# Embedding transposes of a token stage, moved from the first gap of a turn to its end

### What is the reference?

```python
h = 0
for i in range(4):                                    # adaptive embedding
    e = emb[i][clip(x - l, 0, r - l - 1)] @ proj[i].T
    h = h + where((x >= l) & (x < r), e, 0)
h = h * 16
n = layernorm(h)
q, k, v = n @ Wq.T, n @ Wk.T, n @ Wv.T                # 8 heads of 32
q, k = [exp(y), exp(-y)] of (q @ fmq_w.T + fmq_b), of (k @ fmk_w.T + fmk_b)
o = chunked linear attention(q, k, v)                 # causal, with a running state
h = h + (o * rsqrt(mean(o * o) + eps) * rms_w) @ Wo.T
n = layernorm(h)                                      # quarter e uses 256 >> e columns
h = h + softmax attention(q, k, v of n) @ o_w.T + o_b
```

### Which lines change?

The transposes of the embeddings (TensorE), their rounded copies (ScalarE) and their remainders (VectorE) leave the place behind the first chunk's scores, where turn n did them for block n+2. They are now done for block n+3 at the end of turn n, behind the last chunk's step and ahead of the second query or key product of block n-1. Block 2 is done before the first turn, and the rotation of the three buffers follows the new order.

```diff
         def bank_order(n):
...
-            if far:
-                order += [("emb_t", n + 2, k) for k in range(3)]
             if new:
                 order += [("feature", n + 1, 0)]
...
             if old:
-                order += [("qk", n - 1, j) for j in QK[(n - 1) % E]]
+                order += [("qk", n - 1, QK[(n - 1) % E][0])]
+            if n + 3 < BLOCKS:
+                order += [("emb_t", n + 3, k) for k in range(3)]
+            if old:
+                order += [("qk", n - 1, j) for j in QK[(n - 1) % E][1:]]
                 order += [("v2", n - 1, half) for half in range(2)]
...
-        first_order += [("x1_t", 1, k) for k in range(KD)]
+        first_order += [("emb_t", 2, k) for k in range(3)] + [("x1_t", 1, k) for k in range(KD)]
...
                     if now:
                         chunk_scores(n, 0)
-                    if far:
-                        embeddings(n + 2)
                     if new:
                         feature(n + 1, 0)
...
                     if now:
                         chunk_tokens(n, 3)
+                    if n + 3 < BLOCKS:
+                        embeddings(n + 3)
                     if old:
                         for j in QK[(n - 1) % E][1:]:
                             queries_keys(n - 1, j)
...
                 attn_values(0)
+                embeddings(2)
                 first_normed(1)
...
                     if now:
                         keys(n, 0)
-                    if far:
-                        embeddings(n + 2)
...
                     if now:
                         by_token(n, 3)
+                    if n + 3 < BLOCKS:
+                        embeddings(n + 3)
                     if old:
                         queries_keys(n - 1, QK[(n - 1) % E][1:])
...
                     if now:
                         scores(n, 0)
-                    if far:
-                        embeddings(n + 2)
                     if old:
                         rms()
...
                     if now:
                         squares(n, 3)
+                    if n + 3 < BLOCKS:
+                        embeddings(n + 3)
                     if old:
                         queries_keys(n - 1, QK[(n - 1) % E][1:])
                         values(n - 1)
...
                 moments_out(False, True)
+                embeddings(2)
                 first_normed(1)
```

### What does the profiler show before the change?

How to read it: one execution, slowest core, us unless ns; L and a number is a source line. 1 busy time by engine, 2 the same in 40 slices (tenths; PEclk the granted TensorE clock), 3 DMA queues, 4 the chain that set the end, 5 groups by cost and what they waited for, 6 DMA issues and landing times.

```text
span 1692.8 us, 33662 instructions
## 1 busy us (share of the span) xinstructions
PE 1563.5 (92%) x13184; PEld 1036.8 (61%) x13184; DVE 1227.3 (72%) x2891; ACT 902.3 (53%) x1778; POOL 1016.4 (60%) x562
## 2 busy tenths in 40 slices
PE   2589999999999999985799999999999999999997
PEld 2578888888888888764355555555555555555432
DVE  3467877778877877765788888778886888878830
ACT  2345555555554545532046666666665666656664
POOL 6744444544454400110348988888787887886986
PEclk9699999999999999986579999999998999989999
DMA  4313333233333322223818658476675575857443
GB/s 88 34 24 89 77 82 68 56 84 80 81 76 84 80 64 64 76 71 106 199 32 193 130 119 182 109 171 135 137 170 111 128 165 131 194 108 173 94 88 69
DMA packets 102668, 178.65 MB, mean 106 GB/s; under 512 B 29084, under 2 KB 63952, under 8 KB 91600
## 3 DMA queue, kind: packets, MB, share of 16 engines
q0 software_dynamic: 17712, 73.03, 23.7%
q1 hardware_dynamic: 83264, 102.66, 23.0%
q10 hardware_dynamic: 1536, 0.82, 0.3%
HBM read 66.37 MB, written 47.97 MB: 68 GB/s over the span
## 4 chain that ended last, share of the span: by engine, by line
PE 48%; DVE 3%; ACT 1%; DMA 0%; issue 0%; POOLq 0%; ACTq 0%; DVEq 0%
PE ab L1431 16%; PE ab L1377 14%; PE ab L1346 13%; DVE part_max L1580 2%; PE ab L1405 2%; PE ab L1389 2%; PE ab L1360 1%; ACT probs L1504 1%; DMA qs<-scr_lo 0%; PE ab L1353 0%; DVE res L1617 0%; POOLq L1221 0%; ACTq L1512 0%; DVE wide L1596 0%; DVE inv_rows L1602 0%
## 5 line engine op out<-in xcount | busy, mean ns | idle before, releaser
L1580 DVE TENSOR_REDUCE part_max<-ab 128x1 f32<-128x512 f32 x960 | 594.7, 682 | 133.0 <-PE ab L1346 131.1
L1504 ACT ACTIVATE probs<-ab 128x512 f32<-128x512 f32 x960 | 499.6, 602 | 292.2 <-PE ab L1431 288.2
L1554 POOL TENSOR_TENSOR prob_sum<-prob_sum,probs 128x2048 f32<-128x2048 f32 x118 | 549.4, 4656 | 54.0 <-ACT probs L1504 31.7
L1346 PE MATMUL ab<-ks,qs 96*128 96x512 f32 x960 | 406.3, 436 | 14.8 <-DMA qs<-scr_lo 12.7
L1431 PE MATMUL ab<-qs,ks 98*128 98x512 f32 x960 | 407.7, 431 | 5.0 <-ACT probs L1504 5.0
L128 POOL DMA_INDIRECT emb<-in_emb,idx_blk x256 | 250.7, 979 | 251.2 <-PE tb L446 151.4
L1431 PEld LDWEIGHTS ab<-qs,ks 98*128 98x128 f32 x960 | 182.9, 192 | 226.5 <-ACT probs L1504 119.2
L1377 PE MATMUL ab<-probs,vs 128*32 128x512 f32 x1920 | 259.1, 612 | 0.0
L1346 PEld LDWEIGHTS ab<-ks,qs 96*128 96x128 f32 x960 | 192.4, 201 | 76.1 <-DVE part_max L1580 30.3
L380 POOL TENSOR_SCALAR resid<-h,res_scale,shift 128x256 f32<-128x256 f32 x64 | 50.2, 795 | 215.9 <-DVE shift L876 215.9
L1554 POOL TENSOR_TENSOR prob_sum<-probs 128x2048 f32<-128x2048 f32 x15 | 68.6, 4576 | 70.7 <-ACT probs L1504 70.4
(11 more groups left out here) (183 smaller groups left out, 2567.4 us busy)
## 6 DMA issues: line engine op xcount, KB each, us to landing
probs<-probs POOLq DMA_DIRECT2D x59, 1024.0 KB, 7.1
ks<-scr_hi SPq DMA_DIRECT2D x70, 256.0 KB, 6.1
scr_hi<-hi SPq DMA_DIRECT2D x52, 256.0 KB, 3.4
scr_lo<-lo SPq DMA_DIRECT2D x52, 256.0 KB, 3.1
ks<-scr_lo SPq DMA_DIRECT2D x35, 256.0 KB, 6.4
vs<-scr_v SPq DMA_DIRECT2D x35, 256.0 KB, 7.7
scr_v<-v SPq DMA_DIRECT2D x16, 512.0 KB, 4.5
qs<-scr_hi SPq DMA_DIRECT2D x112, 64.0 KB, 7.4
```

Source lines behind the costliest of these rows:

```text
L1346: pe.matmul(max_bank[i % 3][:, :], qs[g % 3][0:ROWS, qt * P:qt * P + P], ks[slot[load_of[g][qt // QB]]][0:ROWS, j * 512:j * 512 + 512], st ...
L1504: act.activation(probs[:, kt % RING, j * 512:j * 512 + 512], score_bank[i % 3][:, :], ACT.Exp, scale=SCALE).then_inc(sem("unit_emptied"), 1)
L1554: pool.tensor_tensor(acc, other, probs[:, kt % RING, :], ALU.add)\
L1580: dve.tensor_reduce(part_max[:, r % 2, qt, j:j + 1], max_bank[i % 3][:, :], AX.X, ALU.max)\
```

### How long did it take before?

| what | value |
|---|---|
| time, median of 3 runs | 1685.83 us (1684.85 to 1686.02) |
| profiled execution, its own time | 1694.56 us |
| its span | 1692.8 us |
| TensorE matmuls busy, whole span | 1563.5 us (92%) |
| VectorE, ScalarE, GpSimd busy, whole span | 1227.3, 902.3, 1016.4 us |
| 60 to 700 us: TensorE, VectorE, ScalarE, GpSimd busy | 611.87, 480.43, 335.00, 272.71 us |
| 60 to 700 us: granted TensorE clock | 0.97 of full speed |

### What was expected?

TensorE was taken to set the pace in the token stage, busy 611.87 of 640 us. The terms 37 + 1 - 24 gave 14 us more, so 1700 us, with a range of 1690 to 1706.

### What happened to the run time?

The kernel now needs 1.1% more time.

The changed kernel took 1703.08 us (median of 4 runs, 1701.60 to 1706.34) where the kernel before took 1685.34 us in the same comparison (1683.55 to 1686.02). The ratio is 1.0109 with a 95% interval of 1.0093 to 1.0125: slower by 17.7 us. The profiled execution of the changed kernel took 1701.6 us, its span is 1699.5 us.

What follows compares the result with a forecast made beforehand.

Steps and rivals of the forecast that it cites:

- three terms: Token stage: 37 us more at twelve ends, 1 us more without an older block, 24 us less at fourteen starts.
- Start of a turn: Without the transposes the feature product starts at once: 1.69 us less per turn, about 24 us in fourteen turns.
- End of a turn: Next query or key product waits for the first embedding tile's buffer: 3.1 us later, about 37 us in twelve turns.
- What follows behind that product: End of a turn: copies, four normalizations and transposes follow in the old order, so the turn ends 3.1 us later.
- The turn without an older block (turn 0): End of that turn: it pays only for the transposes, about 1 us.
- The way to the other side: Turn ends: evictions hide, about 1.04 us added in thirteen turns, 24 us saved at starts: about 1676 us; faster 0.09.
- the first of these terms: Start of a turn: 1.69 us less in each of fourteen turns, about 24 us.
- the rival for the end: Experiments' theory: ScalarE's three copies, 1.66 us, ahead of the last roundings and normalization set the turn's end; no chance given.

Runs made afterwards that it cites:

- the work left out: Changed kernel without transposes, copies and remainders of the embeddings of blocks 3 to 15 (products use block 2's): 1668.08 us, ratio 0.9876.

### Why was the prediction right?

The main cause: the moved transposes landed where the three rotating PSUM buffers were all needed, so that TensorE waited for VectorE to empty them in twelve turns: 10.5 us for the first tile's buffer and 6.3 us for the first query product's. With VectorE's sum of squares of the last chunk put behind the embeddings' remainders and the third tile given a buffer of its own, which takes away no work and both of these waits, the kernel took 1686.30 us against 1686.9 before the change and 1703.08 with it. The ends of the turns were then still 22.0 us longer than before, mostly by the transposes themselves; the shorter starts pay for that.

The forecast was 1700 us, 14 us slower, from three terms.

- Start of a turn, forecast 24 us less over fourteen turns. Measured from the timelines: 25.9 us less. With the embeddings left out of the end the starts kept this length, so the gain was real.
- End of a turn, forecast 3.1 us more in each of twelve turns, 37 us. Measured: 3.26 us, 39.1 us in all. The mechanism was also the one named: the third tile waits for the first query product's buffer (0.61 us), VectorE does the sum of squares ahead of the embeddings' remainders, and the second product waits for the first of these (0.88 us). Putting the squares behind them took 11.7 us off the ends; together with a buffer of its own for the third tile 17.1 us.
- What follows behind that product was forecast to move as a whole. It did: 4.40 us from that product to the next block's transposes, 4.37 before.
- The first turns were mis-sized. The turn without an older block (turn 0) was to cost 1 us, and nothing was set down for doing block 2 ahead of the first turn. The two cost 2.4 and 3.5 us. Ahead of the first turn a tile waits 2.5 us for a buffer that ScalarE still has to copy out. This wait takes the place of one for the normalization, which was 2.1 us in the kernel before; from the begin of the transposes to those of the normalized block it takes 4.90 us. At the end of the turn without an older block ScalarE's copies delay the normalization: without them that end fell from 6.24 to 3.83 us. The 5 us above the forecast 1 are the most of what the sum of 14 us lacks against 19.2 us in the token stage (17.7 us in the timed runs).
- The way to the other side, evictions hidden behind TensorE's work, was put at 1676 us. With the buffer waits taken away the kernel ended at 1686, even with before. The transposes had been priced at 1.04 us, which is the row of eight of them; all twelve in one piece take 1.47 us. The first turns' cost was not in it, and waits for the remainders of queries and keys grew from 4.8 us before to 10.0.

That the first of these terms came so near was luck in part. It was read from a row that begins at 299.74 us and holds eight of the twelve transposes, because the view that it is from cuts off the first four. With an earlier begin, the trace of the kernel before shows all twelve:

```profile
299.25 1.53 PE L446 MATMUL tb<-ident,emb 128*128 128x128 f32 x12
```

From there to the feature product at 301.43 it is 2.18 us, not 1.69, and over the fourteen turns these stretches sum to 33 us. The assumption that the next product wins all of it by starting at once was too good: 25.9 us came back, 1.9 in the ordinary turn. Where the other 7 us went was not taken apart.

ScalarE was the rival for the end, since in the kernel before it goes from the roundings into the normalization with hardly a gap. Leaving its copies out changed nothing (1703.54 us; ends 117.02 against 117.01 us): it only waited longer, 3.24 us in one turn, for the delayed product.

The Trainium skill, Perfetto Trace Analysis, section Optimization Strategy, says that the same gap repeating on the engine that should be saturated can mean that there is too little PSUM for the next tile. This trace agrees in part: two waits, 10.5 and 6.3 us in all, come twelve times each. The further buffer removed the second; the first went with the reordering on VectorE alone, without more PSUM. The Trainium skill, TensorE: Matmul & The Clock Gate, section Architectural detail, calls VectorE's queue strictly first in, first out. The trace agrees: the remainder started at 391.46 us, behind squares that ended at 391.42, though its input had been copied about 1 us earlier.

### What carries over to other kernels?

When work moves to another place in a software pipeline, count the uses of a rotating buffer there and ask of each when its previous use is emptied, in the queue order of the engine that empties it. A transpose of 1.5 us on TensorE cost 3.3 us here, where its eviction stands behind unrelated work on VectorE. Before moving work out of a place for a short wait, look for an idle buffer and for work in the evicting queue that nobody waits for: here the squares, which the next turn needs and this one does not. Such a swap has a price of its own: other remainders, which VectorE then reached later than TensorE needed them, were waited for instead, 5.4 us in place of 2.1 with the swap alone and 10.0 with the further buffer too.

### What did the runs show that was not expected?

The time behind the token stage scatters from execution to execution, although nothing was changed there: from the begin of the last turn to the end of the span it took 960.3 us before, 947.7 us after, 949.5 with the squares moved, 954.0 without the copies, 954.8 with the further buffer and 954.5 with the work left out. That is why the two profiled spans differ by 6.7 us only (1692.8 and 1699.5) while the token stage differs by 19.2 us. The marks inside the turns repeat far better: the start of turn 10 was 9.09 to 9.11 us in the changed kernel and in all four made from it, and the middles of turns 0 to 13 sum to between 361.0 and 361.2 us.

The traces show where the scatter lies. The windows view from the begin of the last turn to the end, before and after, and a stretch of the kernel before:

```profile
732.50:1692.80 960.30, 907.59 (x4944) 474.27 (x4942) 702.30 (x1402) 539.19 (x1084) 698.69 (x228) 0.93 0.59 131
751.80:1699.50 947.70, 895.55 (x4944) 468.32 (x4942) 701.24 (x1402) 538.06 (x1084) 698.66 (x228) 0.94 0.60 133
```

```profile
1250.00:1278.50 28.50, 28.50 (x156) 15.25 (x156) 23.59 (x47) 17.95 (x37) 22.70 (x9) 1.00 0.68 147
1278.60:1292.00 13.40, 13.40 (x42) 7.47 (x41) 6.77 (x15) 4.85 (x9) 11.56 (x4) 0.50 0.39 79
```

Of the 12.6 us between the two stretches 12.0 are TensorE's busy time, for the same 4944 matmuls; its idle time is 52.7 and 52.1 us. In all six traces this idle time lies between 51.2 and 53.6 us and the busy time between 895.6 and 907.6. The granted clock of the two was 0.93 and 0.94. In the kernel before it fell to 0.50, the lower of its two levels (1.2 GHz), for 13.4 us from 1278.6 us on, though TensorE had been busy for all of the 28.5 us ahead of that at a granted clock of 1.00; in the changed kernel it stood at 1.00 from 882.7 to 1691.5 us. So the scatter goes with the clock. What makes the clock fall was not tested.
